# Attention loads issued at the end of the projection, and 513 keys scored as 512 and one

## The chip, the cores and the metric

The kernel runs on one core of one Trainium2 chip. The metric is the device time of one execution in microseconds (us). The engines are TensorE (PE; its weight loads are listed as PEld), VectorE (DVE), ScalarE (ACT), GpSimd (POOL) and SyncE (SP), which issues most of the transfers. The lines of SP's queue are marked SPq.

## The reference, cut to what matters

A small transformer in float32: batch 4, 512 tokens and from the second part on a class token in front, so 513; width 256, 16 heads of 16. Three of its attentions are full softmax attentions, and they are the ones that the change touches:

- "tok": 512 keys, no positional term (`logits = q·k / sqrt(16)`, softmax, times v);
- "rope" (called ALiBi below): 513 keys, q and k rotated, `attn = q·k * SCALE + min(j - i, 0) * slope[head] * 8`, softmax, times v;
- "gqa": 513 keys, 16 query heads on 4 key heads, plain softmax.

Between them lie a linear attention, a segment attention and four feed-forward parts (mixtures of experts and a ternary one), which the change leaves alone.

## The kernel before, in words

The program is a row of stages. At the end of each, `close()` runs a barrier of all engines and clears the stage's semaphores. Every stage owns its tiles, and they are given back at its end.

**Projection, `stage_qkv`.** A loop over the 4 batches. PE makes q and k in four blocks of 128 rows (L435) and v in five blocks of tokens (L427). ACT and DVE take each block of q and k apart into three bfloat16 parts (ACT L472, L477, L479; DVE L514, L520; in the ALiBi layer DVE L504 to L511 first rotate it), which together carry the float32 value. SP stores the parts (L542) and the values (L551) in device memory (`q_parts`, `k_parts`, `v_rows`). At the stage's end SP waits until every store has landed (`half`, `v_out`, L555), and then comes the barrier.

**Attention, `stage_attn(k0, alibi)`.** The work is 16 units, each four heads of one batch. SP loads a unit's stacks of q and k, 6 transfers into `QS[w]` and `KS[w]` for w = 0 to 3 (`load_qk`, L725), and its values (`load_v`, L734, and, where the number of keys is 513, four transfers of one row each for the odd key, L738). Units 0 to 3 are loaded at the head of the stage, the others as buffers come free. At the head SP also loads two small tables, `hot` and `over_rows` (L710, L711); ACT then writes 8 rows of each of the four `KS` from `hot` (L1025, four instructions), and DVE clears tiles (L892 to L901). In the ALiBi stage five tables (distances and slopes) are loaded between unit 0 and unit 1 (L743 to L747); POOL makes from them, for every unit, four tiles `G1[:, j]` of slope times distance (L1089) and one `GL` (L1087).

A unit goes through three steps, and the engines work on three units at a time, in an order that `plan` writes out by hand: pass 1 of unit u+1, pass 2 of unit u, the end of unit u-1.

- *Pass 1* finds each query's largest score. For 4 heads (j) times 4 blocks of 128 queries (i), PE makes the scores into one of two PSUM banks, `slot` (L819), and DVE reduces the bank to one maximum per query: `tensor_reduce` (L951), or in the ALiBi stage `tensor_tensor_reduce`, which adds `G1` on the way (L947, listed as a custom instruction and a read of the accumulator). With 512 keys (tok) a block is one matmul of 512 columns and one reduction. With 513 keys it is two of each, of 257 and 256 columns (`KHALF = HALVES`), and `mx` holds the two maxima. The 513th query of all four heads has two small items of its own (PE L813, DVE L934 or, in the ALiBi stage, L929). So pass 1 has 18 items with 512 keys and 34 with 513, spread evenly over a stretch of the unit's steps. PE may fill a bank only after DVE has released the one before last.
- Then `mm` joins the maxima (L956 to L964), `mt` transposes them (L833, L830) and DVE and ACT write them into the stack (L704, L1051), from which pass 2 subtracts them inside its matmul.
- *Pass 2*: PE makes the transposed scores for 16 pairs of key block and head (L878) and, with 513 keys, one more for the odd key of all heads (L875); in the ALiBi stage DVE adds the bias (L1014); ACT takes the exponential (L1046); PE multiplies with the values (L795, L791).
- *The end*: ACT L1033, PE L840 to L857, DVE L985 to L1001 divide by the sums and write the result.

Of the kernel before, what the change touches and what calls it, by code (L numbers as in the profile page):

```python
# [26 lines left out]
P = 128  # L27
B = 4
# [50 lines left out]
def build(nc, a, out):  # L79
    ctx = ExitStack()  # L80
    with ctx:
# [34 lines left out]
        out_stored = sem("out_stored")  # L116
        tables_loaded = sem("tables_loaded")
# [261 lines left out]
        def stage_qkv(layer, rope):  # L379
# [23 lines left out]
            half = [st.sem(f"stack_out{r}") for r in range(2)]  # L403
# [10 lines left out]
            with nc.Block() as block:  # L414
# [44 lines left out]
                def _(e):  # L459
                    e.wait_ge(attn_loaded[layer], 48)  # L460
                    if not rope:
                        e.sem_inc(q_used, 2)  # L462
                    with e.Fori(0, B) as b:
                        for n in range(4):
# [10 lines left out]
                            if m == 0:  # L475
                                e.wait_ge(half[qk], SLOT_DMA * b + 1)
# [5 lines left out]
                def _(e):  # L482
                    e.sem_inc(v_used, 2)
# [6 lines left out]
                    with e.Fori(0, B) as b:  # L490
                        for what, n in ORDER:
                            if what == "v":
                                q0, qn = QCH[n]
                                e.wait_ge(v_ready, (NV + 1) * b + n + 1)
                                if n == 0:
                                    e.wait_ge(v_out, 16 * NV * b + 1)
# [21 lines left out]
                            if m == 0:  # L518
                                e.wait_ge(half[qk], SLOT_DMA * b + 1)
# [7 lines left out]
                def _(e):  # L527
# [3 lines left out]
                    for r in range(2):  # L531
                        e.sem_inc(half[r], 1)
                    e.sem_inc(v_out, 1)
                    with e.Fori(0, B) as b:
                        def stack_out(qk):
# [5 lines left out]
                            for s in range(NPART):  # L541
                                e.dma_start(dst[:, :, s].rearrange("m b p t -> b p m t")[b],  # L542
                                            parts[qk][s][:, :, :]).then_inc(half[qk], 16)

                        for what, n in ORDER:
                            if what == "qk" and n % 2:
                                stack_out(n // 2)
                            if what == "v":
# [3 lines left out]
                                            vs[n][0:qn, :].rearrange("p (m c) -> p m c", m=KB)).then_inc(v_out, 16)  # L552
# [6 lines left out]
        def stage_attn(k0, alibi):  # L559
# [23 lines left out]
            items1 = [(i, j, h) for j in range(GH) for i in range(NQ - 1) for h in range(KHN)]  # L583
# [12 lines left out]
            QS = [st.sb(f"QS{w}", [P, GH, T], BF16) for w in range(NW)]
            KS = [st.sb(f"KS{w}", [P, GH, T], BF16) for w in range(NW)]
            VG = [st.sb(f"VG{r}", [P, NC - over, GH * VW]) for r in range(2)]
            KL = [st.sb(f"KL{r}", [P, GH, VW], BF16) for r in range(2)]
            VL = [st.sb(f"VL{r}", [P, GH * VW]) for r in range(2)]  # L600
# [8 lines left out]
            over_rows = st.sb("over_rows", [P, GH + 1])  # L609
            hot = st.sb("hot", [P, GH, 1])  # L610
# [3 lines left out]
            if alibi:  # L614
# [5 lines left out]
                scr = [st.sb(f"scr{r}", [P, HALF0]) for r in range(2)]  # L620
# [18 lines left out]
            hot_ready = st.sem("hot_ready")  # L639
            kh_ready = st.sem("kh_ready")  # L640
# [66 lines left out]
            with nc.Block() as block:  # L707
                @block.sync
                def _(e):
                    e.dma_start(hot[R0:R1, :, :], a["hot"][P - R0 - RA:P - R0]).then_inc(hot_ready, 16)  # L710
                    e.dma_start(over_rows[:, :], a["over_rows"]).then_inc(hot_ready, 16)  # L711

                    def load_qk(u, i, r, w):
                        if isinstance(u, int) and u < NW:
                            pass
                        else:
                            e.wait_ge(s2_ready, (u - NW + 1) * N2)
                        for dst, src, many in ((QS, QSD, ((0, 1, 3), (1, 1, 2), (2, 1, 1))),
                                               (KS, KSD, ((0, 3, 1), (0, 2, 1), (0, 1, 1)))):
                            rows = src.rearrange("m b s (d g j) t -> (m b) s d g j t", d=HD, j=GH)[i, :, :, r]  # L720
                            p0 = 0
                            for s0, n, times in many:
                                p1 = p0 + n * times * HD
                                part = rows[s0:s0 + n] if times == 1 else rows[s0:s0 + 1].to_broadcast([times, HD, GH, T])
                                e.dma_start(dst[w][p0:p1, :, :], part.rearrange("s d j t -> s d (j t)")).then_inc(loaded[w], 16)  # L725
                                p0 = p1

                    def load_v(u, i, r):
                        if not (isinstance(u, int) and u < 2):
                            e.wait_ge(ou_ready, u + 1)  # L730
# [2164 lines left out]
```

## Time and profile before

| | |
|---|---|
| median of 3 runs | 3538.08 us (3534.01 to 3542.62) |
| the profiled execution: its time | 3544.37 us |
| its span | 3542.6 us |
| busy: PE, PEld, DVE, ACT, POOL | 2584.5, 1451.7, 1874.3, 1047.7, 543.4 us |
| granted TensorE clock, mean | 0.81 of full |
| tok: projection, attention | 27 to 99 us, 108 to 456 us |
| ALiBi: projection, attention | 1011 to 1131 us, 1139 to about 1720 us |
| gqa: projection, attention | 2803 to 2878 us, 2886 to about 3330 us |

The span is what the trace covers; the time has some 2 us more around it. Busy time says how long an engine had an instruction at work, not that the kernel waited for it. The granted clock is the share of TensorE's 2.4 GHz that the chip allowed; 0.50 is 1.2 GHz. A row of the timeline gives the start, the duration, engine, line, operation, and the number of merged instructions; the bracket gives how long the engine was idle before and what released it.

### The profile page before, as it was taken

The numbers are of one execution on the slowest core, as the hardware profiler recorded it, in microseconds if no ns is written. First come the engines' busy times: TensorE is split into PE (matmuls) and PEld (weight loads), VectorE is DVE, ScalarE is ACT, GpSimd is POOL, SyncE is SP. The second block draws the span as 40 slices with busy tenths as digits, with TensorE's granted clock in tenths as the row PEclk, the third lists the DMA queues.
The fourth block names the chain that finished last, engine by engine and source line by source line (L and its number), as shares of the span: only waits on it lengthen the run. The fifth ranks groups of instructions, "written<-read, shape, count | busy, mean of one in ns | idle before, by whom it ended". The sixth has DMA issues, their size and how long they took to land. (4 is left out here: it accounts for less than half of the span.)

```text
span 3542.6 us, 49669 instructions
## 1 busy us (share of the span) xinstructions
PE 2584.5 (73%) x13164; PEld 1451.7 (41%) x13165; DVE 1874.3 (53%) x5111; ACT 1047.7 (30%) x1909; POOL 543.4 (15%) x495
## 2 busy tenths in 40 slices
PE   6688868667266678787799995744596458888697
PEld 3233345544143233333366664424364223333354
DVE  3577745512244676777455554895122446666543
ACT  3355532211012233333322111112132234444343
POOL 0000000230400433334100000232401200000111
PEclk9799978788668565657699997875698678788899
DMA  6322130122234211110000002000211351111000
GB/s 213 84 54 54 30 123 16 39 85 74 66 120 101 49 30 31 34 27 19 24 1 1 0 1 95 0 0 20 75 59 50 85 130 36 37 38 37 4 0 24
DMA packets 137650, 174.15 MB, mean 49 GB/s; under 512 B 20103, under 2 KB 120119, under 8 KB 136471
## 3 DMA queue, kind: packets, MB, share of 16 engines
q1 hardware_dynamic: 111702, 143.94, 14.6%
q0 software_dynamic: 13824, 16.93, 1.8%
q10 hardware_dynamic: 11968, 11.54, 1.0%
q8 instruction: 58, 0.95, 0.1%
q14 instruction: 98, 0.80, 0.1%
HBM read 108.21 MB, written 64.05 MB: 49 GB/s over the span
## 5 line engine op out<-in xcount | busy, mean ns | idle before, releaser
L1046 ACT ACTIVATE stage_E<-stage_S 128x513 f32<-128x513 f32 x800 | 470.3, 600 | 684.1 <-DVE stage_S L1014 330.1
L819 PE MATMUL stage_slot<-stage_KS,stage_QS 96*128 96x256 bf16 (+2 forms) x1280 | 439.9, 360 | 230.0 <-DMA stage_KS<-k_parts 72.2
L951 DVE TENSOR_REDUCE stage_mx<-stage_slot 128x1 f32<-128x512 f32 (+2 forms) x768 | 361.9, 510 | 119.3 <-PE stage_slot L819 110.8
L819 PEld LDWEIGHTS stage_slot<-stage_KS,stage_QS 96*128 96x128 bf16 x1280 | 128.3, 104 | 575.5 <-DVE stage_mx L947 219.4
L878 PE MATMUL stage_S<-stage_QS,stage_KS 104*128 104x257 bf16 (+1 forms) x1536 | 343.1, 318 | 17.3 <-ACT stage_E L1046 13.3
L795 PE MATMUL stage_AV<-stage_E,stage_VG 128*32 128x257 f32 (+1 forms) x3072 | 300.3, 482 | 14.8 <-ACT stage_E L1046 13.6
L947 DVE CUSTOM_DVE_ANT_0 stage_scr<-stage_slot,stage_G 128x257 f32<-128x257 f32 (+1 forms) x512 | 205.9, 423 | 113.3 <-PE stage_slot L819 82.7
L2215 PE MATMUL stage_gu<-stage_xT,FW 128*128 128x342 f32 x816 | 252.8, 453 | 0.0
L878 PEld LDWEIGHTS stage_S<-stage_QS,stage_KS 104*128 104x128 bf16 x1536 | 141.8, 108 | 126.5 <-ACT stage_E L1046 55.3
L296 PE MATMUL stage_tr<-ident,stage_ln_xn 114*128 114x114 f32 x144 | 33.0, 406 | 207.5 <-DVE stage_ln_xn L221 207.5
L2215 PEld LDWEIGHTS stage_gu<-stage_xT,FW 128*128 128x128 f32 x816 | 154.4, 191 | 67.3 <-issue 1.4
L1089 POOL TENSOR_SCALAR stage_G<-ATW,stage_SL 128x969 f32<-128x969 f32 x64 | 173.5, 2711 | 13.3 <-POOL stage_G L1089 9.3
L1014 DVE SCALAR_TENSOR_TENSOR stage_S<-ATW,stage_SL,stage_S 128x513 f32<-128x513 f32 (+3 forms) x256 | 139.9, 553 | 42.8 <-PE stage_S L878 39.4
L2232 PE MATMUL stage_py<-FW,stage_h 128*114 128x256 f32 x612 | 149.6, 380 | 11.5 <-DVE stage_ya L2383 11.0
L2042 PE MATMUL stage_bk<-FW,stage_hT 128*128 x416 | 112.5, 408 | 56.0 <-issue 38.9
L2395 DVE TENSOR_TENSOR stage_h<-stage_sg,stage_gu 128x342 f32<-128x342 f32 x102 | 52.1, 511 | 174.5 <-ACT stage_sg L2284 174.4
L357 POOL TENSOR_TENSOR H<-H,stage_tmp 114x256 f32 x72 | 52.3, 726 | 593.5 <-DVE stage_tmp L346 589.8
L2085 POOL DMA_INDIRECT stage_XN<-y_slots,stage_pos x72 | 82.7, 1149 | 391.1 <-DMA y_slots<-stage_ys 369.8
L2015 PE MATMUL stage_bk<-FW,stage_xT 128*128 x352 | 138.3, 544 | 5.1 <-issue 4.1
L2284 ACT ACTIVATE stage_sg<-stage_gu 128x342 f32<-128x342 f32 x102 | 46.6, 457 | 296.1 <-PE stage_gu L2215 296.0
L435 PE MATMUL stage_pq<-XT,ATW 128*128 x384 | 100.3, 412 | 40.2 <-ACTq L462 29.4
L427 PE MATMUL stage_pv<-ATW,stage_xb 128*114 128x512 f32 (+1 forms) x240 | 114.4, 606 | 19.8 <-DVE stage_vs L497 19.8
(292 smaller groups left out, 3980.4 us busy)
## 6 DMA issues: line engine op xcount, KB each, us to landing
stage_VG<-v_rows SPq DMA_DIRECT2D x48, 256.0 KB
stage_xs<-x_slots SPq DMA_DIRECT2D x44, 256.0 KB, 2.8
y_slots<-stage_ys ACTq DMA_DIRECT2D x44, 256.0 KB, 2.2
v_rows<-stage_vs SPq DMA_DIRECT2D x48, 228.0 KB
x_slots<-stage_zero SPq DMA_DIRECT2D x1, 10240.0 KB, 33.3
q_parts<-stage_part SPq DMA_DIRECT2D x36, 256.5 KB, 4.1
k_parts<-stage_part SPq DMA_DIRECT2D x36, 256.5 KB, 5.2
stage_QS<-q_parts SPq DMA_DIRECT2D x48, 192.4 KB
```

The source lines that it names most:

```text
L427: m = e.matmul(pv[n % 2][0:qn, :], xb[:, kb, q0:q0 + qn], ATW[:, kb, 512:1024], start=kb == 0, stop=kb == KB - 1)
L795: m = e.matmul(AV[VW * j:VW * j + VW, W0 + h0:W0 + h0 + hw], VG[r][0:cn, c, VW * j:VW * j + VW], E[(r * NC + c) % 2 * GH + j][0:cn, h0:h0 ...
L819: e.matmul(ps[0:qn, 0:hw], QS[w1][0:R0, j, q0:q0 + qn], KS[w1][0:R0, j, h0:h0 + hw], start=True, stop=True).then_inc(slot_ready, 1)
L878: m = e.matmul(tile[0:cn, W0 + h0:W0 + h0 + hw], KS[w][0:R1, j, c0:c0 + cn], QS[w][0:R1, j, h0:h0 + hw], start=True, stop=True)
L947: e.tensor_tensor_reduce(scr[n % 2][0:qn, 0:hw], ps[0:qn, 0:hw], G1[0:qn, j, C0 - q0 + h0:C0 - q0 + h0 + hw], 1.0, -BIG, ALU.add, ALU.max, ...
L951: e.tensor_reduce(mx[0:qn, i, j, h:h + 1], ps[0:qn, 0:hw], AX.X, ALU.max)\
L1014: e.scalar_tensor_tensor(out=v, in0=D2[0:cn, C0:C0 + T - c0], scalar=SL[r][0:cn, j:j + 1], in1=v, op0=ALU.mult, op1=ALU.add).then_inc(sa_r ...
L1046: e.activation(E[(r * NC + c) % 2 * GH + j][0:cn, :], S2[(r * N2 + s) % 2][0:cn, W0:W0 + T], ACT.Exp, scale=HD ** -0.5).then_inc(e_ready, 1)
L1089: e.tensor_scalar(G1[:, j, :], D1[:, :], SL[r1][:, j:j + 1], None, ALU.mult)\
L2015: m = e.matmul(o, xT[r][:, kb, g, :], FW1[:, kb, bass.ds(col, GW)], start=kb == 0, stop=kb == KB - 1)
L2215: m = e.matmul(gu[slot][g][:, 0:CW], FW1[:, kb, w0:w0 + P], xT[r][:, kb, :], start=kb == 0, stop=kb == KB - 1)
L2232: m = e.matmul(y, hb[(r * NX + x) % 2][b][:, TP * j:TP * j + TP], FW2[:, x * NHB + b, :], start=b == 0, stop=b == NHB - 1)
```

## The change

1. `QS`, `KS`, `VG`, `KL`, `VL`, `hot` and `over_rows` move into a class `Stacks` that is made before the projection and lives until the attention is over. In the tok and gqa layers (`keep`) the tiles that the stores read, `parts` and `vs`, live as long.
2. The loads of units 0 to 3 and the values of units 0 and 1 are issued by SP at the end of the projection, behind its last stores. In the tok and gqa layers SP no longer waits there for the last stores to land; it does so in the attention stage, ahead of its loop. In the ALiBi layer it still waits, after it has issued the loads.
3. `hot` and `over_rows` are loaded, and the eight rows of the four `KS` written by ACT, at the head of the projection; DVE's clearing of `KL` and `VL` moves there too. The ALiBi tables are still loaded at the head of the attention, now as its first transfers.
4. With 513 keys pass 1 has for each block of queries one matmul of 512 columns (keys 0 to 511) and one reduction, and for each block i one more item `LAST` for key 512: four matmuls of one column, one for each head, into columns 0 to 3 of a bank, and one `tensor_copy` of 128x4 into `mx[:, i, :, 1]`. That is 16 + 4 + 2 = 22 items where there were 34. The layer with 512 keys keeps its 18.

```python
 # projection, ACT, ahead of everything else
+e.wait_ge(hot_in, 32)
+for w in range(ks.NW):
+    e.activation(ks.KS[w][r0:r1, :, :], ks.hot[r0:r1, :, :].to_broadcast([ks.RA, GH, T]), ACT.Copy)
 # projection, SP, at the head
+e.dma_start(hot[...], a["hot"][...]).then_inc(hot_in, 16)
+e.dma_start(over_rows[:, :], a["over_rows"]).then_inc(hot_in, 16)
 # projection, SP, at the end
-for r in range(2):
-    e.wait_ge(half[r], B * SLOT_DMA + 1)
-e.wait_ge(v_out, B * 16 * NV + 1)
+for r in range(2):
+    e.wait_ge(parts_out[r], ks.parts_base + 2 * SLOT_DMA)
+ks.load_qk(e, 0, 0, 0)
+e.wait_ge(values_zero, ks.number + 1)
+e.wait_ge(values_out, ks.values_base + 16 * NV)
+ks.load_v(e, 0, 0)
+ks.load_qk(e, 0, 1, 1)
+ks.load_v(e, 0, 1)
+ks.load_qk(e, 1, 0, 2)
+ks.load_qk(e, 1, 1, 3)
+if not ks.keep:
+    for r in range(2):
+        e.wait_ge(parts_out[r], ks.parts_base + B * SLOT_DMA)
+    e.wait_ge(values_out, ks.values_base + B * 16 * NV)
 # attention, the items of pass 1
-items1 = [(i, j, h) for j in range(GH) for i in range(NQ - 1) for h in range(KHN)]
+items1 = [(i, j, 0) for j in range(GH) for i in range(NQ - 1)]
+if not k0:
+    items1 += [(i, LAST, 0) for i in range(NQ - 1)]
 # attention, PE
+if j == LAST:
+    e.sem_inc(begun, 1)
+    for j in range(GH):
+        m = e.matmul(ps[0:qn, j:j + 1], QS[w1][0:R0, j, q0:q0 + qn], KS[w1][0:R0, j, T - 1:T], start=True, stop=True)
+    m.then_inc(slot_ready, 1)
+    continue
+e.matmul(ps[0:qn, :], QS[w1][0:R0, j, q0:q0 + qn], KS[w1][0:R0, j, K0:K0 + 512], start=True, stop=True).then_inc(slot_ready, 1)
 # attention, DVE
+if j == LAST:
+    ps = next_slot()
+    e.tensor_copy(mx[0:qn, i, :, 1], ps[0:qn, 0:GH]).then_inc(slot_used, 1)
+    continue
-e.tensor_reduce(mx[0:qn, i, j, h:h + 1], ps[0:qn, 0:hw], AX.X, ALU.max).then_inc(slot_used, 1)
+e.tensor_reduce(mx[0:qn, i, j, 0:1], ps[0:qn, :], AX.X, ALU.max).then_inc(slot_used, 1)
```

The `tensor_tensor_reduce` of the ALiBi layer is changed in the same way.

## Rows read from the trace of the kernel before

**Rows 1.** The page's costliest groups: weight loads of pass 1.
```profile
L819 PEld LDWEIGHTS stage_slot<-stage_KS,stage_QS 96*128 96x128 bf16 x1280 | 128.3, 104 | 575.5 <-DVE stage_mx L947 219.4
```

**Rows 2.** Two windows of one unit each at full clock: tok, then gqa.
```profile
core 0: us, PE busy (x) PEld busy (x) DVE busy (x) ACT busy (x) POOL busy (x), PEclk, DMA share, GB/s
...
358.20:378.10 19.90, 16.42 (x139) 6.83 (x136) 14.74 (x30) 10.79 (x18) 0.00 (x0) 1.00 0.22 53
...
3104.60:3129.00 24.40, 19.82 (x174) 9.08 (x174) 17.29 (x49) 11.50 (x19) 0.00 (x0) 1.00 0.19 43
```

**Rows 3.** Windows of units at a lower clock: ALiBi, then gqa.
```profile
1598.80:1633.00 34.20, 26.66 (x170) 10.41 (x165) 24.98 (x98) 11.80 (x19) 12.79 (x7) 0.70 0.13 31
...
3153.90:3181.90 28.00, 24.41 (x165) 10.02 (x164) 17.42 (x48) 11.50 (x19) 0.00 (x0) 0.74 0.17 38
```

**Rows 4.** Timeline, DVE: reductions of 512 columns (tok) and of 257 and 256 (gqa).
```profile
372.27 3.23 DVE L951 TENSOR_REDUCE stage_mx<-stage_slot 128x1 f32<-128x512 f32 x5 [0.19 <-PE stage_slot L819]
...
3121.65 3.64 DVE L951 TENSOR_REDUCE stage_mx<-stage_slot 128x1 f32<-128x257 f32 x9 [0.37 <-PE stage_slot L819]
...
3128.80 0.18 DVE L976 COPY stage_KL<-stage_KS 104x4 bf16<-104x4 bf16 x1 [0.76 <-PE stage_slot L833]
```

**Rows 5.** Timeline, tok: SP from the projection's last stores on, and PE's first matmul.
```profile
97.86 1.87 SPq L551 DMA_DIRECT2D v_rows<-stage_vs  x3
108.35 0.30 SPq L710 DMA_DIRECT2D stage_hot<-in_hot  x1
...
119.11 7.30 SPq L725 DMA_DIRECT2D stage_QS<-q_parts  x3
...
130.01 1.64 SPq L725 DMA_DIRECT2D stage_KS<-k_parts  x3
...
122.75 1.01 PE L819 MATMUL stage_slot<-stage_KS,stage_QS 96*128 96x512 bf16 x2 [24.22 <-DMA stage_KS<-k_parts]
```

**Rows 6.** Timeline, tok: ACT's rows of the four stacks.
```profile
110.34 7.31 ACT L1025 ACTIVATE stage_KS<-stage_hot 8x2052 bf16<-8x2052 f32 x4 [15.12 <-DMA stage_over_rows<-in_over_rows]
```

**Rows 7.** Timeline, gqa: the same places as rows 5.
```profile
2875.53 2.12 SPq L551 DMA_DIRECT2D v_rows<-stage_vs  x3
...
2886.57 2.01 SPq L725 DMA_DIRECT2D stage_QS<-q_parts  x3
...
2909.42 1.38 SPq L725 DMA_DIRECT2D stage_KS<-k_parts  x3
...
2900.06 0.59 PE L819 MATMUL stage_slot<-stage_KS,stage_QS 96*128 96x257 bf16 x2 [23.84 <-DMA stage_KS<-k_parts]
```

**Rows 8.** Timeline, ALiBi: SP, POOL's first instruction, DVE's first and last of pass 1.
```profile
1129.39 1.80 SPq L551 DMA_DIRECT2D v_rows<-stage_vs  x3
...
1145.09 0.43 SPq L747 DMA_DIRECT2D stage_DL<-in_alibi_over  x1
...
1167.83 1.42 SPq L725 DMA_DIRECT2D stage_KS<-k_parts  x3
...
1158.16 0.38 POOL L1059 TENSOR_SCALAR stage_slopes<-stage_slopes 128x64 f32<-128x64 f32 x1 [56.46 <-DMA stage_DL<-in_alibi_over]
...
1162.79 0.43 DVE L947 CUSTOM_DVE_ANT_0 stage_scr<-stage_slot,stage_G 128x257 f32<-128x257 f32 x1 [23.19 <-POOL stage_G L1089]
...
1181.17 0.42 DVE L929 CUSTOM_DVE_ANT_0 stage_scr<-stage_slot,stage_GL 128x256 f32<-128x256 f32 x1
```

**Rows 9.** A window of 2 us: the end of the first loads' transfers in ALiBi.
```profile
1180.00:1182.00 2.00, 0.75 (x8) 0.28 (x8) 1.53 (x10) 0.00 (x0) 2.00 (x1) 0.50 0.05 21
```

**Rows 10.** The head of the three projections: DMA in a window, ACT's first instructions, SP.
```profile
28.00:30.00 2.00, 2.00 (x7) 1.55 (x6) 0.00 (x0) 0.20 (x1) 0.00 (x0) 1.00 1.09 384
...
30.96 0.69 ACT L472 ACTIVATE stage_xf<-stage_pq,COLS 128x513 f32<-128x513 f32 x1 [2.76 <-PE stage_pq L435]
...
1011.29 0.43 SPq L530 DMA_DIRECT2D stage_sin<-in_sin  x1
...
1019.57 0.63 ACT L477 ACTIVATE stage_part<-stage_xf 128x513 bf16<-128x513 f32 x1 [9.85 <-DVE stage_xf L511]
...
2807.99 0.69 ACT L472 ACTIVATE stage_xf<-stage_pq,COLS 128x513 f32<-128x513 f32 x1 [5.23 <-PE stage_pq L435]
```

More of the change, by code:

```diff
@@ L116, in build @@
         out_stored = sem("out_stored")
+        parts_out = [sem(f"parts_out{r}") for r in range(2)]
+        values_out = sem("values_out")
+        stack_loaded = [sem(f"stack_loaded{w}") for w in range(4)]
+        values_loaded = [sem(f"values_loaded{r}") for r in range(2)]
+        values_zero = sem("values_zero")
         tables_loaded = sem("tables_loaded")
@@ L386, in stage_qkv @@
             rest = [st.sb(f"rest{r}", [P, T]) for r in range(2)]
-            parts = [[st.sb(f"part{n}_{r}", [P, KB, T], BF16) for n in range(3)] for r in range(2)]
+            if not ks.keep:
+                ks.own_parts(st.sb)
+            parts, vs = ks.parts, ks.vs
             xb = st.sb("xb", [P, KB, T])
-            vs = [st.sb(f"vs{c}", [TP, NH * VW]) for c in range(len(QCH))]
             pq = [st.psum(f"pq{r}", [P, 1024]) for r in range(2)]
@@ L402, in stage_qkv @@
             p3_ready = st.sem("p3_ready")
-            half = [st.sem(f"stack_out{r}") for r in range(2)]
+            hot_in = st.sem("hot_in")
             xb_ready = st.sem("xb_ready")
@@ L568, in stage_attn @@
             nk = T - k0
-            KCH = [(c, min(P, T - c)) for c in range(k0, T, P)]
+            KCH, over = ks.KCH, ks.over
             NC = len(KCH)
-            over = KCH[-1][1] == 1
             N2 = (NC - over) * GH + over
-            KHALF = ((1, 512),) if k0 else HALVES
-            KHN = len(KHALF)
+            K0 = k0
+            LAST = -1
             QP = [(q, min(P, T - q)) for q in range(0, T, P)]
@@ L587, in stage_attn @@
             OWN = 3
-            R0 = NSLOT * HD
-            RA = 2 * GH
+            R0, RA, NW = ks.R0, ks.RA, ks.NW
             R1 = R0 + RA
-            NW = 4
             MT = ((0, 2), (2, NQ))
[L596 to L600, printed above, removed]
+            QS, KS, VG, KL, VL = ks.QS, ks.KS, ks.VG, ks.KL, ks.VL
+            over_rows = ks.over_rows
             E = [st.sb(f"E{n}", [P, T]) for n in range(2 * GH)]
@@ L619, in stage_attn @@
                 G1 = st.sb("G1", [P, GH, 2 * T - (T - QCH[-1][0])])
-                scr = [st.sb(f"scr{r}", [P, HALF0]) for r in range(2)]
+                scr = [st.sb(f"scr{r}", [P, 512]) for r in range(2)]
                 DL = st.sb("DL", [P, T])
@@ L709, in _ @@
                 def _(e):
[L710 to L730, printed above, removed]
-                        v = VD.rearrange("m b t c -> (m b) t c")
-                        c0, cn = KCH[0][0], KCH[0][1]
-                        full = NC - over
-                        e.dma_start(VG[r][0:cn, 0:full, :],
-                                    v[i, c0:c0 + full * cn, r * P:r * P + P].rearrange("(c t) f -> t c f", t=cn))\
-                            .then_inc(v_loaded[r], 16)
-                        for j in range(GH * over):
-                            e.dma_start(VL[r][VW * j + VW - 1:VW * j + VW, VW * j:VW * j + VW],
-                                        v[i, T - 1:T, r * P + VW * j:r * P + VW * j + VW]).then_inc(v_loaded[r], 16)
-                    load_qk(0, 0, 0, 0)
                     if alibi:
@@ L1022, in _ @@
                     e.sem_inc(ou_ready, 2)
-                    e.wait_ge(hot_ready, 32)
-                    for w in range(NW):
-                        e.activation(KS[w][R0:R1, :, :], hot[R0:R1, :, :].to_broadcast([RA, GH, T]), ACT.Copy).then_inc(kh_ready, 1)
                     def step(u, r, pair, w, quad, n0, do1, do2, do3):
@@ L2717, in build @@
         stage_norm()
-        stage_qkv(2, True)
-        stage_attn(0, True)
+        ks = Stacks(1, 0, False)
+        stage_qkv(2, True, ks)
+        stage_attn(0, True, ks)
+        ks.mem.close()
         stage_project(1024, 512, False, none)
@@ L2732, in build @@
         stage_norm()
-        stage_qkv(4, False)
-        stage_attn(0, False)
+        ks = Stacks(2, 0, True)
+        stage_qkv(4, False, ks)
+        stage_attn(0, False, ks)
+        ks.mem.close()
         stage_project(1024, 512, False, none)
```

162 lines of the change are left out of this document (105 added, 57 removed).

## The prediction

> **What bounds the kernel now.** I read the page first (its costliest groups), then windows of single units of each attention stage, then the timeline of one unit, then the timeline around the three places where a projection ends and an attention begins. Three attention stages take some 1,370 of 3,543 us, and the change touches only them and the heads and ends of their projections.
>
> The groups show PE's weight loads of pass 1 behind 575 us of idle time, most of it waiting for DVE to release a bank [rows 1]. So in pass 1 PE waits for DVE. The windows show what this costs: a tok unit (18 items in pass 1) takes 19.9 us at full clock, a gqa unit (34 items and the odd key's extras) 24.4 us [rows 2]. The timeline of DVE shows why: nine reductions of 257 or 256 columns run back to back in 3.64 us, 0.404 each, five of 512 columns in 3.23 us, 0.646 each [rows 4]. Twice as many columns cost 1.6 times as much. Each run of short ones also begins after 0.37 us of idle time, that of the long ones after 0.19: while PE multiplies with the values, DVE uses up two short banks and starves, but not two long ones. An ALiBi unit takes 34.2 us, with DVE busy for 25.0, PE for 26.7, and the clock at 0.70 [rows 3]: neither is full, they hand each other small pieces.
>
> At the joints the picture is another. In tok SP has issued its last store at 99.73, the attention's first transfer comes at 108.35, and PE's first matmul, released by the load of unit 0, at 122.75 [rows 5]: 24.22 us of idle PE. In gqa it is 23.84 us [rows 7]. In ALiBi the first reduction comes at 1162.79, and what it waits for is the tables, then POOL [rows 8]. This is some 80 us over the three layers (24, 24 and, from 1131.2 to 1162.8, 32), which an earlier load could give back. Whether it does is decided by SP, since the next stage begins only when SP, too, is at the barrier.
>
> **Part 1, pass 1 with 513 keys, gqa.** Removed per unit: 32 reductions of 0.404 = 12.9 us. Added: 16 of 0.646 = 10.3 us, and four items LAST. The trace has no such item. Its DVE part is near the copy of 104x4 at 0.18 us [rows 4]; PE needs four weight loads of 0.104 = 0.42 us [rows 1] and then hands over (0.19 to 0.37 us, the idle brackets of the reductions [rows 4]). So it costs between 0.18 (all hidden) and 0.8 us (nothing hidden); I take 0.45, since PE has free time there. One place of the Trainium skill prices the copy: "VectorE: DVE Perf Modes", the section on the trn2 errata, gives 120 cycles and one per column at 0.96 GHz from PSUM, 0.13 us for 4 columns, an estimate by that page; all 64 of gqa's copies would then be 3 us cheaper than by 0.18. By the sum alone a unit gains 12.9 - 10.3 - 1.8 = 0.8 us. By the other route, the tok unit with four LAST items and the odd key's step (one exponential more, ACT 11.50 against 10.79 us [rows 2]), it becomes 19.9 + 1.8 + 0.7 = 22.4, a gain of 2.0. The difference is the starving, which long reductions cover. I take 2.1, as the shape of the unit will be tok's; bounds -0.5 (LAST at 0.8, no starving saved) and 3.5. Fifteen units run beside a pass 1: 15 x 2.1 = 31 us. The first pass, which runs alone, gives 1 us. Then the clock: four of the gqa units take about 28 us at a clock of 0.74 (one is shown) instead of 24.4 [rows 3, 2], and tok's lose it less often. A denser PE should lose it less; I take 8 of the some 14 us. **gqa: -40 us** (-15 to -65).
>
> **Part 2, the same in ALiBi.** The first pass shows the items' pace at low clock with nothing else going on: 34 items from 1162.79 to 1181.6, 0.55 us each [rows 8]. With the 0.24 us that 255 more columns cost (0.646 - 0.404) a long item is 0.79. Per unit, 32 items at 0.40 to 0.55 (12.8 to 17.6 us) become 16 at 0.65 to 0.79 (10.4 to 12.6) and four LAST (0.7 to 3.2): from 0.8 us lost to 4.3 gained. I take 2.0, near the middle, since PE at low clock has its own length here. 15 x 2.0 = 30, and the first pass 18.8 - (16 x 0.79 + 4 x 0.5 + 2 x 0.55) = 3. POOL's tiles stay hidden: POOL is busy for 12.8 of the 34.2 us [rows 3]. **ALiBi: -33 us** (+10 to -65).
>
> **Part 3, the head of the projections.** ACT now waits for `hot`, and then writes the four stacks, 7.31 us [rows 6]; in the attention this lay under the wait for the loads and cost nothing. There `hot` is issued at 108.35 and ACT starts at 110.34, 2.0 us later [rows 5, 6]. In tok the projection begins near 26.9, and the DMA engines are full of weights till about 30 (share 1.09, 384 GB/s [rows 10]); `hot` lands near 31, ACT is free near 38.5, and its first work was at 30.96: +7.5. In ALiBi `hot` is issued behind sin, at 1011.7, lands by 1014.5 (the 2.0 us and 0.8 for the half megabyte ahead of it), ACT is free at 1022 instead of 1019.57: +2.4. In gqa ACT was last busy at 2802.8 (2807.99 - 5.23) and the block begins a microsecond later, so ACT is free near 2803.8 + 2.0 + 7.3 = 2813 instead of 2808: +4.5. Everything in the first batch hangs on ACT's parts, so nothing hides it. DVE's clearing lies under its first wait. **+14 us** (11 to 17).
>
> **Part 4, the joints.** What moves is 24 loads of q and k and the values' 2 (tok) or 10. In tok these 26 issues took SP from 109.1 to 131.65, 22.5 us, with one group of three at 7.30 us against 1.64 for another [rows 5]: when many transfers are outstanding SP is held up at the issue. This lay beside pass 1 and cost nothing. Now it lies ahead of the barrier, and PE, DVE, ACT and POOL wait for it. From 99.7 on: 99.7 + 22.5 = 122.2, the barrier 1.2 (ACT's end at 1009.7 to SP's first transfer at 1010.9 [rows 10]), so PE begins at 123.5 to 127, the later the more the stores still under way hold SP up; before, 122.75. I take +3. In gqa 2886.57 to 2910.8 is 24.2 us; from 2877.65 on this ends at 2901.9, PE begins at 2903.3 to 2908, before 2900.06 [rows 7]: +5. In ALiBi the loads without the tables took 3.3 + 23.7 = 27 us (unit 0, then 1145.5 to 1169.25); from 1131.2 on they end at 1158.2, the block begins at 1159.4 and the tables are issued by 1161.7. They stand behind the four units: the transfers of these ended some 12.5 us after the last issue (1169.25; hardly any by 1181 [rows 8, 9]), so till about 1170.7, and the tables' 1.26 MB take about 5 more. POOL begins near 1175.5 instead of 1158.16: +17 (11 to 22). **Joints: +25 us** (-9 to +36).
>
> **Sum**: -40 - 33 + 14 + 25 = -34 us on the profiled execution's 3544.4, 3510. That execution is 6.3 us above the median of the runs; so I forecast 3504.
>
> **Rivals.** *The issue does not hold SP up.* Only part of the issue time is fixed (1.3 to 2.0 us for a group of three): 13.8 us in tok, 15.6 with ten value loads. The attentions would begin at 115 and 2895 (-8, -6), POOL near 1163 (+5): joints -9, 3470. For it: the wait for the stores is gone in two layers. Against it: the 7.30 us [rows 5], and more transfers outstanding than before, the stores. The Trainium skill, "DMA: Bandwidth & Descriptors", the section on issuing engines not being separate queues, calls the sequencer's time to start a transfer usually small beside the transfer; that is this rival's side, and rows 5 speak against it. Chance 0.15.
>
> *Slower: pass 1's reductions are not what the units wait for.* If PE's fixed order with pass 2 sets the length, 24.4 and 34.2 us stay but for 0.5 us, 30 units give 15 and the first passes 4, and +39 remains from heads and joints: +20, 3558. It decides below 39 / 30 = 1.2 us per unit. For it: PE is busy for 0.8 of a unit, and the last items, now four small ones, crowd the end of pass 1. Against it: tok's units. Chance 0.12; a case close to that point, about 3538, has 0.08.
>
> *The clock follows.* ALiBi units run at 0.70. If denser work lifted it as in tok, they would take some 3 to 4 us less, 15 x 3.5 = 52: 3452. Against it: PE still waits there often. Chance 0.13.
>
> **Chances.** Forecast 0.52, the others as above. Less than 0.2% (7 us) can't be told from no change. Faster: 0.52 + 0.15 + 0.13 = 0.80; same 0.08; slower 0.12. The range that leaves out the clock's case and most of the slower one: 3460 to 3545; the likeliest case alone 3475 to 3530.
>
> **What would show it.** ACT's four copies at the head of each projection and its first part 7.5, 2.4 and 4.5 us later; SP issuing for over 20 us behind the last stores while the other engines are idle; PE's first matmul of tok no earlier than 122; POOL's first instruction in ALiBi some 17 us later after the barrier's end than before; reductions of 512 at 0.65 us, copies of 128x4 under 0.2; gqa units near 22.3 us at full clock, ALiBi near 32. Wrong would be: units shorter by under 1.2 us, SP done in under 16 us, or a changed clock in ALiBi.

## The result, and the profile after

| | time, us (lowest to highest) | ratio to before (95% interval) |
|---|---|---|
| before | 3536.05 (3530.8 to 3542.6) | |
| changed | 3443.01 (3439.3 to 3457.1) | 0.9743 (0.9711 to 0.9776) |

The change makes the kernel 2.6% faster, 93 us. That is faster, as forecast, but almost three times the 34 us of the sum, and below the low end of the range. The profiled execution of the changed kernel took 3457.1 us, with a span of 3455.3 at a mean granted clock of 0.833; the span is 87.3 us below that of before.

**Heads of the projections.** ACT in tok, then ALiBi, then gqa (timeline; they answer to [rows 6, 10]):

```profile
31.52 7.31 ACT L531 ACTIVATE layer_KS<-layer_hot 8x2052 bf16<-8x2052 f32 x4 [3.62 <-DMA layer_over_rows<-in_over_rows]
38.84 0.69 ACT L544 ACTIVATE stage_xf<-stage_pq,COLS 128x513 f32<-128x513 f32 x1
...
1031.73 7.31 ACT L531 ACTIVATE layer_KS<-layer_hot 8x2052 bf16<-8x2052 f32 x4 [6.57 <-DMA layer_over_rows<-in_over_rows]
1039.05 0.63 ACT L549 ACTIVATE stage_part<-stage_xf 128x513 bf16<-128x513 f32 x1
...
2743.42 7.31 ACT L531 ACTIVATE layer_KS<-layer_hot 8x2052 bf16<-8x2052 f32 x4 [2.94 <-DMA layer_over_rows<-in_over_rows]
2750.74 0.69 ACT L544 ACTIVATE stage_xf<-stage_pq,COLS 128x513 f32<-128x513 f32 x1
```

ACT goes from the four copies straight to its first work. In tok that is 38.84 instead of 30.96: 7.9 us. In the other layers count from ACT's last work before the stage: in ALiBi 13.9 us (1025.16 to 1039.05) instead of 9.85, in gqa 10.25 (2740.49 to 2750.74) instead of 5.23.

**Joints.** SP in tok behind its last stores, PE's first matmuls of tok and gqa, and POOL's and DVE's first instructions in ALiBi (timeline; they answer to [rows 5, 7, 8]):

```profile
105.80 2.25 SPq L627 DMA_DIRECT2D v_rows<-layer_vs  x3
108.31 2.63 SPq L432 DMA_DIRECT2D layer_QS<-q_parts  x3
...
119.73 6.39 SPq L432 DMA_DIRECT2D layer_QS<-q_parts  x3
...
129.47 1.64 SPq L432 DMA_DIRECT2D layer_KS<-k_parts  x3
...
132.45 1.01 PE L874 MATMUL stage_slot<-layer_KS,layer_QS 96*128 96x512 bf16 x2 [25.98 <-DVEq L950]
...
2845.33 1.01 PE L874 MATMUL stage_slot<-layer_KS,layer_QS 96*128 96x512 bf16 x2 [27.51 <-DVEq L950]
...
1188.77 0.38 POOL L1105 TENSOR_SCALAR stage_slopes<-stage_slopes 128x64 f32<-128x64 f32 x1 [69.18 <-DMA stage_DL<-in_alibi_over]
...
1193.39 0.69 DVE L1000 CUSTOM_DVE_ANT_0 stage_scr<-stage_slot,stage_G 128x512 f32<-128x512 f32 x1 [21.20 <-POOL stage_G L1135]
```

SP issues for 22.8 us behind its last stores, one group of three again at over 6 us, and PE starts 1.3 us after SP's last issue. What releases PE has changed: before it was the load's landing, now it is DVE's first step in the new stage; unit 0's loads were issued first, from 108.31 on. PE starts 24.4 us after SP's last store in tok (108.05 to 132.45) against 23.0 before: late by 1.8 us beyond the 7.9 of the head. In gqa PE idles 3.7 us longer. In ALiBi the first reduction comes 46.6 us after the last stores (1146.76 to 1193.39) against 31.6: 15 us; POOL starts 42.0 us after them (1188.77) against 27.0.

**Units.** Windows of single units of after, ALiBi and then gqa (they answer to [rows 3, 2]):

```profile
1270.40:1299.50 29.10, 23.89 (x164) 9.11 (x159) 23.33 (x70) 11.35 (x19) 12.80 (x7) 0.77 0.16 38
1414.80:1444.50 29.70, 25.18 (x175) 9.61 (x174) 23.31 (x70) 12.04 (x20) 12.80 (x7) 0.71 0.16 36
...
2960.51:2982.12 21.61, 17.89 (x169) 8.04 (x163) 15.56 (x35) 11.50 (x19) 0.00 (x0) 1.00 0.21 51
2909.39:2936.94 27.55, 24.48 (x165) 10.06 (x164) 15.95 (x36) 11.50 (x19) 0.00 (x0) 0.69 0.16 40
```

A gqa unit at full clock is 2.8 us shorter, 21.6 against 24.4. An ALiBi unit is 5.4 us shorter on the mean of 15, 29.1 against 34.5, and, the first unit apart, it runs at a clock of 0.71 to 0.88 where it had 0.61 to 0.70. Groups of DVE's instructions over nine ALiBi units of before (1284.7 to 1598.8), and over ten of after (1299.5 to 1589.4); behind the bar stands the idle time ahead of the group:

```profile
L947 DVE CUSTOM_DVE_ANT_0 stage_scr<-stage_slot,stage_G 128x257 f32<-128x257 f32 (+1 forms) x288 | 116.2, 423 | 52.0 <-PE stage_slot L819 48.0 <-DVE stage_mx L947 2.0 <-issue 0.6
L1014 DVE SCALAR_TENSOR_TENSOR stage_S<-ATW,stage_SL,stage_S 128x513 f32<-128x513 f32 (+3 forms) x144 | 78.8, 553 | 20.2 <-PE stage_S L878 18.0 <-DVE stage_ON L988 2.0
...
L929 DVE CUSTOM_DVE_ANT_0 stage_scr<-stage_slot,stage_GL 128x257 f32<-128x257 f32 (+1 forms) x18 | 7.7, 426 | 8.3 <-PE stage_slot L813 8.3
```

```profile
L1000 DVE CUSTOM_DVE_ANT_0 stage_scr<-stage_slot,stage_G 128x512 f32<-128x512 f32 x160 | 107.9, 687 | 23.3 <-PE stage_slot L874 22.2
L1064 DVE SCALAR_TENSOR_TENSOR stage_S<-ATW,stage_SL,stage_S 128x513 f32<-128x513 f32 (+3 forms) x160 | 87.6, 553 | 23.4 <-PE stage_S L931 19.9 <-DVE stage_ON L1038 2.3
...
L979 DVE CUSTOM_DVE_ANT_0 stage_scr<-stage_slot,stage_GL 128x257 f32<-128x257 f32 (+1 forms) x20 | 8.4, 426 | 4.1 <-PE stage_slot L862 2.4 <-issue 1.6
...
L989 DVE COPY stage_mx<-stage_slot 128x4 f32<-128x4 f32 x40 | 5.8, 158 | 0.0
```

Ahead of the reductions of pass 1 DVE was idle for 52.0 / 9 = 5.8 us of a unit, and is now for 23.3 / 10 = 2.3. Ahead of the bias it is idle as before (2.2 and 2.3). DVE's busy time fell by only 1.6 us, from 24.9 to 23.3. So two thirds of the gain (3.5 of 5.4 us) is waiting that no longer happens.

### The profile page after: what moved, and what is told of

Same layout as the page of the kernel before. It is cut to its first block and busy times, and to the rows that moved or that the text cites. A ratio compares the mean times of both kernels' runs of the same rounds, so it can differ in the third digit from the quotient of the medians.

```text
span 3455.3 us, 48318 instructions
## 1 busy us (share of the span) xinstructions
PE 2492.4 (72%) x13164; PEld 1406.5 (41%) x13165; DVE 1824.6 (53%) x4471; ACT 1043.5 (30%) x1906; POOL 544.1 (16%) x495
## 5 line engine op out<-in xcount | busy, mean ns | idle before, releaser
L874 PE MATMUL stage_slot<-layer_KS,layer_QS 96*128 96x512 bf16 x768 | 351.7, 459 | 201.0 <-DVEq L950 80.2
L1004 DVE TENSOR_REDUCE stage_mx<-stage_slot 128x1 f32<-128x512 f32 x512 | 327.9, 686 | 66.2 <-PE stage_slot L874 61.2
L931 PE MATMUL stage_S<-layer_QS,layer_KS 104*128 104x257 bf16 (+1 forms) x1536 | 324.0, 303 | 18.5 <-ACT stage_E L1092 14.1
L844 PE MATMUL stage_AV<-stage_E,layer_VG 128*32 128x257 f32 (+1 forms) x3072 | 281.9, 456 | 14.8 <-ACT stage_E L1092 13.9
L874 PEld LDWEIGHTS stage_slot<-layer_KS,layer_QS 96*128 96x128 bf16 x768 | 79.7, 104 | 425.9 <-DVE stage_mx L1004 140.7
L1000 DVE CUSTOM_DVE_ANT_0 stage_scr<-stage_slot,stage_G 128x512 f32<-128x512 f32 x256 | 172.3, 687 | 58.9 <-PE stage_slot L874 34.9
L931 PEld LDWEIGHTS stage_S<-layer_QS,layer_KS 104*128 104x128 bf16 x1536 | 133.6, 104 | 153.8 <-issue 61.0
L2330 ACT ACTIVATE stage_sg<-stage_gu 128x342 f32<-128x342 f32 x102 | 46.6, 457 | 298.9 <-PE stage_gu L2261 298.7
```

What stands on the lines that cost most here:

```text
L844: m = e.matmul(AV[VW * j:VW * j + VW, W0 + h0:W0 + h0 + hw], VG[r][0:cn, c, VW * j:VW * j + VW], E[(r * NC + c) % 2 * GH + j][0:cn, h0:h0 ...
L874: e.matmul(ps[0:qn, :], QS[w1][0:R0, j, q0:q0 + qn], KS[w1][0:R0, j, K0:K0 + 512], start=True, stop=True).then_inc(slot_ready, 1)
L931: m = e.matmul(tile[0:cn, W0 + h0:W0 + h0 + hw], KS[w][0:R1, j, c0:c0 + cn], QS[w][0:R1, j, h0:h0 + hw], start=True, stop=True)
L1000: e.tensor_tensor_reduce(scr[n % 2][0:qn, :], ps[0:qn, :], G1[0:qn, j, C0 - q0:C0 - q0 + 512], 1.0, -BIG, ALU.add, ALU.max, mx[0:qn, i, j, ...
L1004: e.tensor_reduce(mx[0:qn, i, j, 0:1], ps[0:qn, :], AX.X, ALU.max).then_inc(slot_used, 1)
```

## The experiments

All ratios are to the kernel before; "the new pass 1" is part 4 of the list of the change. `loads`, `unit0`, `unit0_tables` and `best` are made from the changed kernel, the others from the kernel before. The code shown is cut to what matters.

**The two halves of the change.** `pass1` has the new pass 1 and the old loads, `loads` the new loads and the old pass 1:

```diff
 # pass1
-items1 = [(i, j, h) for j in range(GH) for i in range(NQ - 1) for h in range(KHN)]
+items1 = [(i, j, 0) for j in range(GH) for i in range(NQ - 1)]
+if not k0: items1 += [(i, LAST, 0) for i in range(NQ - 1)]
```

> Part 4 of the change list alone (one bank of 512 columns and the LAST items); the loads, hot and the clearing stay where they were. By the two traces the heads cost 14 us and the joints 22, so this kernel should be 36 us below the changed one: near 3407. The ALiBi units should last 29.1 us as in the changed kernel, at a granted clock of 0.77, if their gain is the pass's own. Rival: part of the ALiBi gain comes with the earlier loads (all four units are there before the first, so the early units wait less) or with the phase in which the stage begins; then the units take 30 us or more and the whole 3420 or more.

Measured: 3409.1 us, ratio 0.9634 (0.9600 to 0.9667); ALiBi units of 29.05 us.

> The other half alone: units 0 to 3 loaded at the projection's end, hot and ACT's rows at the head of the projection, pass 1 as before in short banks. If heads and joints are plain costs: before plus 36 us, near 3572, with ALiBi units of 34.5 us. Rival: the earlier loads help the units; then it is less than 3560 and the ALiBi units are shorter than 34.

Measured: 3572.0 us, ratio 1.0094 (1.0061 to 1.0127); ALiBi units of 34.6 us. The halves add up within the scatter. The new pass 1 is worth 123 us by the medians against the runs of before beside it, 129 by its ratio. The new places of loads, `hot` and ACT's rows cost 40 us by the medians of `loads`, 33 by its ratio, and 34 by the changed kernel less `pass1`. And the units owe nothing to the earlier loads.

**What makes the ALiBi unit shorter.** Three kernels give PE, DVE, or both their instructions of before back, and keep the number of banks handed over. `dve_split` and `both_split` leave the maximum of keys 0 to 255 out:

```diff
 # pe_split, ALiBi only
-e.matmul(ps[0:qn, :], ..., KS[w1][0:R0, j, K0:K0 + 512], ...)
+for h0 in (0, 256): m = e.matmul(ps[0:qn, h0:h0 + 256], ..., KS[w1][0:R0, j, K0 + h0:K0 + h0 + 256], ...)
 # dve_split, ALiBi only; both_split has both
-e.tensor_tensor_reduce(scr[...][0:qn, :], ps[0:qn, :], ..., mx[0:qn, i, j, 0:1])
+for h0 in (0, 256): m = e.tensor_tensor_reduce(scr[...][0:qn, h0:h0 + 256], ps[0:qn, h0:h0 + 256], ...)
```

> pass1, but in the ALiBi layer each bank of 512 columns is made by two matmuls of 256 columns, each with its own weight load: PE's work per block is that of the kernel before, DVE's and the number of hand-offs that of the change. If the 5.4 us per ALiBi unit are DVE's hand-offs (12 items fewer per unit), the unit stays near 29.5 us (16 more weight loads, partly hidden) and the kernel within 10 us of pass1. If they come from PE's lighter work and the clock that follows it, the unit goes back to 32 us or more at a granted clock near 0.70, and the kernel is 40 us or more above pass1.

Measured: 3416.4 us, ratio 0.9647 (0.9610 to 0.9684), not to be told from `pass1`. Thirteen of the 15 ALiBi periods are 26.7 to 30.0 us long, two are 37.4 and 36.2. So PE's weight loads and matmuls per block are not what was saved.

> pass1, but in the ALiBi layer DVE reduces each bank of 512 columns in two instructions of 256 (the first one's maximum is dropped, so pass 2 subtracts the largest of keys 256 to 512 only): DVE's work per block is that of the kernel before, PE's and the number of banks that of the change. 16 more instructions per unit cost 2 x 0.41 - 0.69 = 0.13 to 0.2 us each on DVE, 2 to 3 us, and no hand-off. If hand-offs are the cause, the unit takes 31 to 32 us, the kernel is 30 to 45 us above pass1. If DVE's number of instructions itself is the cause it goes back to 34; if PE's work and the clock are the cause it stays under 30.

Measured: 3430.7 us, ratio 0.9705 (0.9672 to 0.9737); units of 30.6 us at a mean clock of 0.71. DVE's 16 instructions more cost 1.5 us a unit, near what they add to its busy time (24.4 against 23.2). That doesn't bring back 34.5.

> pass1 with both splits in ALiBi: two matmuls of 256 columns and two reductions of 256 columns for each bank (the first maximum dropped, as in dve_split). PE and DVE do the instructions of the kernel before, and the four LAST items on top; only the banks are handed over 22 instead of 34 times a unit. If the hand-offs are what the prediction priced too low, the units stay near 30.6 us as in dve_split. If the shorter instructions on both sides together are the cause, they return to 34 us. One unit in four may be 7 us longer, as in pe_split, where PE stood still once in each round of the loop with nothing in the trace that it waited for.

Measured: 3436.2 us, ratio 0.9728 (0.9699 to 0.9757). Two periods are 37.3 and 36.1 us, the 13 others 30.4 on the mean. Below are a window of four of these units, with the columns of [rows 2], and DVE's reductions in it:

```profile
1204.98:1328.44 123.46, 99.00 (x720) 43.38 (x720) 98.07 (x405) 47.31 (x77) 51.16 (x28) 0.72 0.15 35
```

```profile
L962 DVE CUSTOM_DVE_ANT_0 stage_scr<-stage_slot,stage_G 128x256 f32<-128x256 f32 x128 | 48.3, 420 | 9.6 <-PE stage_slot L829 8.9
```

This is the decisive pair. `both_split` runs on both engines the reductions and matmuls of before, 32 of each, plus the LAST items. DVE's busy time is 24.5 us a unit (before 24.9). At a clock of 0.72 its unit takes 30.9; at 0.70 that of before takes 34.2 [rows 3]. The idle time ahead of a unit's reductions is 9.6 / 4 = 2.4 us and not 5.8. The two kernels differ in how often a bank is handed over, 22 times and 34 times a unit, and in what one bank holds, up to 512 columns and 257. Of the 5.4 us that is 3.3 at about the same clock, and 4.0 between the means (34.5 and 30.4, without the two long periods). Which of the two counts, fewer hand-overs or more columns made ahead in the two banks, isn't shown: no run has four banks of 256 columns, say. For the second speaks `last_two` below, where two hand-overs fewer a unit changed ALiBi's by 0.2 us only; but those were items with no idle time ahead of them.

**The clock.** `before_fill` and `pass1_fill` are the kernel before and `pass1`, with nothing changed but that the score matmuls of ALiBi's pass 2 are made twice:

```diff
+for _ in range(2 if alibi else 1):
     m = e.matmul(tile[0:cn, ...], KS[w][0:R1, j, c0:c0 + cn], QS[w][0:R1, j, h0:h0 + hw], start=True, stop=True)
```

> The kernel before (short banks, loads as before) with each matmul of pass 2's scores in ALiBi made twice into the same place: nothing changes but that PE has 32 more matmuls and weight loads per unit. If the granted clock is what holds the ALiBi units and PE's activity is what grants it, the clock rises from 0.65 and the unit is no longer than 34.5 us, or shorter. If PE's own work counts for the unit, it takes 3 to 7 us more (32 x 0.11 at 2.4 GHz to 0.21 at 1.2 GHz), 50 to 100 us above the kernel before, and the clock tells whether more activity raises or lowers it.

Measured: 3529.8 us, ratio 0.9984 (0.9965 to 1.0002). Four of its units; the columns are those of [rows 2]:

```profile
1416.50:1452.80 36.30, 30.52 (x207) 14.73 (x206) 25.25 (x98) 11.86 (x20) 12.79 (x7) 0.72 0.13 30
1452.80:1484.90 32.10, 25.20 (x200) 12.91 (x194) 24.96 (x98) 11.79 (x19) 12.79 (x7) 0.89 0.15 34
1484.90:1522.10 37.20, 26.79 (x202) 13.55 (x201) 24.68 (x98) 11.82 (x20) 12.79 (x7) 0.86 0.14 30
1522.10:1556.40 34.30, 27.63 (x202) 13.78 (x196) 25.11 (x98) 11.79 (x19) 12.79 (x7) 0.80 0.14 32
```

With more work for PE the clock is higher, 0.72 to 0.89 where it was 0.61 to 0.70, and the unit is no longer on the mean (34.2). Among these four the higher clock goes with the shorter unit, 36.3 at 0.72, 34.3 at 0.80, 32.1 at 0.89, but for the one of 37.2, in which PE stands still (last section). That the clock alone makes them shorter isn't shown: they are different units of the round. And even at 0.89 a unit with short banks takes 32.1; one of `pass1` takes 28.1 at 0.88, and one of `pass1_fill`, with the same added work, 29.2:

```profile
1241.53:1269.58 28.05, 21.22 (x169) 8.72 (x164) 23.11 (x70) 11.94 (x20) 12.79 (x7) 0.88 0.18 39
```

```profile
1234.82:1263.97 29.15, 24.18 (x201) 12.10 (x195) 23.24 (x69) 11.81 (x19) 12.79 (x7) 0.88 0.17 37
```

> pass1 with pass 2's score matmuls in ALiBi made twice, as in before_fill. There the clock rose from 0.65 to 0.72 to 0.89. If the clock is worth in pass1 what the units show (27.9 us at 0.88 against 30.1 at 0.72) and PE's added work is hidden, units fall to 28 us apart from the one in four with PE's standstill: the whole within 10 us of pass1. If PE's added work is on the path, units are 30 us or more although the clock is higher.

Measured: 3418.9 us, ratio 0.9667 (0.9621 to 0.9712). Apart from two of 34.8 and 34.6 the ALiBi units take 27.8 to 29.7, nearly all at 0.83 to 0.94, on the mean 28.8. The whole is 9.8 us above `pass1`, so the added work takes back what the clock gives. The first outcome came in the whole (within 10 us), not in the units, which stayed between its 28 and the rival's 30.

How the 5.4 us divide: the periods of `pass1` are 28.1 us at 0.88 and 29.5 to 30.2 at 0.72; those of before 34.2 at 0.70 and 36.0 at 0.61. At 0.70 to 0.72 they are some 4.2 us apart; what is left, 1.2 us, goes with the rise of the mean clock, from 0.65 to 0.76 over all 15 periods (0.79 over the ten shown above). That part is read from units that ran at different clocks, and no run held the clock alone fixed.

**Where the joints' cost lies.** `unit0` issues only unit 0's six loads at the projection's end, with `hot` and ACT's rows back in the attention; `unit0_tables` moves the ALiBi tables' five transfers there too, ahead of them:

```diff
 # unit0, projection, SP, against the changed kernel
 ks.load_qk(e, 0, 0, 0)
-ks.load_v(e, 0, 0); ks.load_qk(e, 0, 1, 1); ks.load_v(e, 0, 1); ks.load_qk(e, 1, 0, 2); ks.load_qk(e, 1, 1, 3)
 # unit0, attention, SP, behind the tables: hot, over_rows, and then
+ks.load_qk(e, 0, 1, 1); ks.load_v(e, 0, 0); ks.load_v(e, 0, 1); ks.load_qk(e, 1, 0, 2); ks.load_qk(e, 1, 1, 3)
```

> The changed kernel with only unit 0's six loads of q and k issued at the projection's end; hot, over_rows and ACT's rows back in the attention, and there the tables (ALiBi), hot, over_rows, unit 1, the values, units 2 and 3. If what costs in the changed kernel is SP's issuing of all 26 loads ahead of the barrier and ACT's rows at the head, both are gone and the load of unit 0 is hidden: tok's PE begins soon after 108 instead of 122.75 (-12), gqa's after 2888 instead of 2900 (-10), ALiBi's tables come before the loads, POOL near 1150 instead of 1158 (-7). Against pass1's 3409 some 29 us less, near 3380. Rival: the time between the projection's end and the first matmul is the barrier and the landing of whatever SP issued last; then no more than 5 us below pass1.

Measured: 3380.9 us, ratio 0.9556 (0.9522 to 0.9591). SP and PE in tok:

```profile
100.97 3.70 SPq L432 DMA_DIRECT2D layer_QS<-q_parts  x3
104.72 1.38 SPq L432 DMA_DIRECT2D layer_KS<-k_parts  x3
107.10 0.28 SPq L780 DMA_DIRECT2D layer_hot<-in_hot  x1
...
113.81 6.64 SPq L432 DMA_DIRECT2D layer_QS<-q_parts  x3
...
116.86 1.03 PE L870 MATMUL stage_slot<-layer_KS,layer_QS 96*128 96x512 bf16 x2 [18.24 <-DMA layer_KS<-k_parts]
```

PE starts 16.2 us after SP's last store (100.71 to 116.86), before 23.0, with the change 24.4; the issue that is held up, 6.64 us here, lies for the most part beside PE's work again. The load needs 10.8 us from its last issue (106.10) to release PE, so this joint is now bounded by landing, and the expected 12 us are 7. In ALiBi POOL's first instruction comes 20.1 us after the last store, before 27.0. The median is 28 us below that of `pass1`, the profiled execution 39 us. In the profiled ones the three joints, from the last store to the first reduction, are 5.5, 5.6 and 7.3 us shorter, 18 in all, and gqa's units give 17, as they lost the clock less often in this run (22.3 us on the mean against 23.4).

> unit0, but the five ALiBi tables are issued at the end of that projection too, ahead of unit 0. It tells whether POOL's late start in ALiBi is the tables' place. They are 1.26 MB and would be in flight while SP waits for the last stores: POOL begins some 6 us earlier than in unit0, so 5 us less. Rival: the tables hold back the last stores, for which SP waits in that layer, and nothing is won.

Measured: 3374.1 us, ratio 0.9550 (0.9518 to 0.9582), within the scatter of `unit0`. POOL's first instruction comes 11.3 us after the last store, 9 earlier, but its first G tile 20.4 us after it, only 1.4 earlier. It is released by DVE, which waits for `hot` there. SP issues `hot` behind the tables and unit 0, at 1128.63, and ACT, which waits for the same transfers, starts at 1139.84:

```profile
1139.84 7.31 ACT L1082 ACTIVATE layer_KS<-layer_hot 8x2052 bf16<-8x2052 f32 x4 [24.66 <-DMA layer_over_rows<-in_over_rows]
```

**Fewer items still.** `last_two` is `pass1` with the four LAST items of a unit joined to two of eight matmuls and one copy of 128x8 (below without PE's side). The number must stay even, as the two banks take turns.

```diff
-items1 += [(i, LAST, 0) for i in range(NQ - 1)]
+items1 += [(i, LAST, 0) for i in range(0, NQ - 1, 2)]
-e.tensor_copy(mx[0:qn, i, :, 1], ps[0:qn, 0:GH])
+e.tensor_copy(mx[:, i:i + 2, :, 1], ps[:, 0:2 * GH].rearrange("p (i j) -> p i j", j=GH))
```

> pass1 with the odd key's four items of a unit joined to two: eight one-column matmuls into a bank and one copy of 128x8. If a unit is priced by the number of hand-offs between PE and DVE, two items fewer are worth 2 x (0.16 busy + 0.15 wait) = 0.6 us in each of 32 units of ALiBi and gqa: 15 to 20 us below pass1. Rival: the small items lie in time that PE and DVE have anyway, or PE's eight matmuls in a row (0.48 us) make DVE wait as long: within 4 us of pass1.

Measured: 3381.1 us, ratio 0.9570 (0.9538 to 0.9602), 28 us below `pass1` by the medians, 23 by the ratios. The gain is not evenly spread. ALiBi units are 28.9 us (29.05 in `pass1`): there the rival holds. gqa units are 21.4 on the mean; the eight other runs with the new pass 1 have 22.3 to 23.7. At full clock the difference is 0.7 us (20.93 against 21.61). The full clock held in 11 of the 15 periods, against 5 in `pass1`; but `unit0`, with four LAST items, has 10, so that part may be chance:

```profile
2863.50:2884.43 20.93, 17.66 (x166) 7.95 (x160) 15.27 (x33) 11.36 (x19) 0.00 (x0) 1.00 0.23 51
```

`best` is `unit0_tables` and `last_two` in one:

> unit0_tables and last_two in one: 3374 less the 28 us that joining the LAST items gave, near 3346, if the two are additive (one is at the stages' joints, the other in gqa's units). Rival: part of the 28 us was the clock's chance dips in tok and gqa; then 3360.

Measured: 3362.9 us (3349.9 to 3374.5), ratio 0.9512 (0.9483 to 0.9540): the rival's number. The kernel is 4.9% faster than before and 2.3% faster than with the change as it was made. The two gains don't add up in full: from `unit0_tables` to `best` the joining gave 11 us, which is what 0.7 us in each of gqa's units comes to. The rest of the 28 us fits units at a chance clock.

## Why the prediction was right and wrong

The terms of the sum, against the two profiled executions (a unit's period runs from one `maxima_rows` copy of DVE to the next, 15 periods for each layer):

| term | predicted | measured | how |
|---|---|---|---|
| heads | +14 | +16.9 | 7.9 + 4.0 + 5.0 |
| joints | +25 | +20.5 | 1.8 + 3.7 + 15 |
| gqa | -40 | -36.7 | units 390.6 to 356.0, first pass -2.1 |
| ALiBi | -33 | -83.3 | units 516.8 to 436.4, first pass -2.9 |
| not foreseen | 0 | -4.8 | tok's units +6.9, the stretches between the attentions -1.2 and -9.6, the bodies of the ALiBi and gqa projections -3.9 and -1.2, behind gqa's last unit +4.2 |
| sum | -34 | -87.4 | spans: -87.3 |

The line "not foreseen" is small because its parts, from -9.6 to +6.9 us, cancel; no run explains them, and they are luck for the sum.

**Part 1, gqa, held.** 2.8 us at full clock where 2.1 was taken, and fewer clock dips regained: the mean clock of gqa's units went from 0.855 to 0.865 only. A LAST item costs 0.32 us (four in 1.28), inside its bounds; its copy takes 0.15 to 0.16 us. The starving of short banks, read from the difference between tok's and gqa's brackets, is real, but little of it was saved. These are DVE's groups over the last 14 units of before (2946.6 to 3308.7), then of after (2883.9 to 3217.3):

```profile
L951 DVE TENSOR_REDUCE stage_mx<-stage_slot 128x1 f32<-128x257 f32 x448 | 174.5, 422 | 53.8 <-PE stage_slot L819 47.5
...
L934 DVE TENSOR_REDUCE stage_mx<-stage_slot 128x1 f32<-128x257 f32 (+1 forms) x28 | 11.8, 421 | 3.4 <-PE stage_slot L813 3.4
```

```profile
L1004 DVE TENSOR_REDUCE stage_mx<-stage_slot 128x1 f32<-128x512 f32 x224 | 144.0, 686 | 27.5 <-PE stage_slot L874 25.6
...
L984 DVE TENSOR_REDUCE stage_mx<-stage_slot 128x1 f32<-128x257 f32 (+1 forms) x28 | 11.9, 425 | 13.7 <-PE stage_slot L862 12.4
...
L989 DVE COPY stage_mx<-stage_slot 128x4 f32<-128x4 f32 x56 | 8.9, 160 | 10.1 <-PE stage_slot L870 9.1
```

The idle time ahead of the reductions fell from 53.8 / 14 = 3.8 to 27.5 / 14 = 2.0 us a unit, but 1.5 us of new idle time lie ahead of the LAST copies and the two items of the 513th query, the crowd at the end of pass 1 that the slower rival named.

**Part 2 is the step that failed.** The mechanism was right, its size was off: 5.4 us a unit, not 2.0, which is 50 of the 53 us by which the sum was wrong. Its bound of 4.3 us a unit was too low too. The prediction took 2.0 "near the middle, since PE at low clock has its own length here". The groups of the steady units above give its three terms, busy time and the idle time ahead taken together: the 32 short reductions took (116.2 + 52.0) / 9 = 18.7 us, expected were 12.8 to 17.6; the 16 long ones (107.9 + 23.3) / 10 = 13.1, expected 10.4 to 12.6; the four LAST copies 5.8 / 10 = 0.6 with no idle time, expected 0.7 to 3.2. That is 5.0 us saved, and the idle time ahead of the two items of the 513th query fell by another 0.5 (8.3 / 9 to 4.1 / 10). The period fell by as much, 5.4, so PE's own length held nothing back.

The upper end of the working was the pace of the first pass, 0.55 us an item "with nothing else going on". A short item of a steady unit has 0.58, of which 0.18 is waiting, and the sum was then sized far below that end. This could have been asked of the trace before: the 5.8 us of idle ahead of the reductions was there. With half as many banks more than half of it went, since the wait ahead of one stayed nearly the same (0.18 and 0.15 us). For gqa the prediction had checked the sum of durations against a unit that already had the new shape (tok's), and that check brought it from 0.8 to 2.1; ALiBi had no such unit, and the sum of durations was taken nearly as it was.

**Part 3 held** within 3 us. The largest error is ALiBi's 4.0 instead of 2.4: ACT, which waits for `hot`, began 6.6 us after its last work and not 4.8.

**Part 4 held**: 1.8, 3.7 and 15 us against 3, 5 and 17. SP's issues did take 22.8 us in tok and 24 in the other two, and everything waited for them. That decides against the first rival, that the issue isn't held up. The Trainium skill, "DMA: Bandwidth & Descriptors", the section on issuing engines not being separate queues, calls this time usually small relative to the transfer; in this case a group of three takes between 1.3 and 7.3 us. `loads` shows heads and joints alone at +33 to +40, forecast at +39.

**The slower rival** needed a gain under 1.2 us a unit and is out. **The clock's rival** named 3452 us, nearest to the result, and its sign came too: the mean clock in ALiBi rose from 0.65 to 0.76. But it was to bring 3 to 4 us a unit, and by `both_split` most of the units' gain is there at a clock of 0.72. By the periods at like clock it brought some 1.2 us a unit, 18 in all. So of the 3.4 us by which the term was short some 2.2 are waiting and 1.2 go with the clock, which isn't shown by itself. Without those 18 us the time would have been near 3461, an estimate, just inside the range: the waiting makes most of the error, and the two together put it outside.

## What to carry to other kernels

Where two engines hand each other small buffers, price a change of their number by busy time and idle time per item in the steady stretch, not by the pace of a stretch in which they run alone; here a third fewer and fuller banks were worth more than the busy time saved (3.5 us of waiting against 1.6). Issue ahead of a barrier only the transfers that the next stage's first instruction needs: six loads gave a gain, all of them (26 in tok, 34 in the other layers) a loss. An edit with several parts should be run in its halves: the change as made hid a loss of 33 to 40 us behind a gain of 123.

## What the runs showed that was not expected

- **More instructions in PE's loop, and PE stands still once a round.** In `pe_split` PE has 16 pairs of matmul and weight load more in each ALiBi unit. Twice, 124 us and so four units (one round of the loop) apart, it stands still ahead of the last matmuls with the values, with nothing in the trace that it waits for; the unit is 7 to 8 us longer. `both_split`, `before_fill` and `pass1_fill` show it too, at 3 to 7 us a unit; the kernel before, `pass1` and `dve_split` don't. At the same time the queue that carries instructions has 77 packets (78 in the filled kernels) instead of 58; that the code is loaded again in each round fits this, and was not tested by itself. First the group of PE in the long unit of `pe_split`, then the instruction queue of `pass1`, and then that of `pe_split`:

```profile
L797 PE MATMUL stage_AV<-stage_E,stage_VG 128*32 128x257 f32 (+1 forms) x64 | 8.0, 607 | 4.3 <-issue 4.3
```

```profile
q8 instruction: 58, 0.95, 0.1%
```

```profile
q8 instruction: 77, 1.26, 0.2%
```

- **Idle work can pay for itself.** 32 useless matmuls in each ALiBi unit of the kernel before left the time where it was (0.9965 to 1.0002), while the granted clock was at 0.72 to 0.89 where it had been at 0.61 to 0.70.
- **tok's units, which the change leaves alone, come mostly in two lengths**, 19.8 us at full clock and 21.3 to 21.4 at a granted clock of 0.92, with from 2 to 6 of 15 periods at 21 us or more from run to run. This alone moves a run by up to 7 us, as much as some of the effects sought here.
